# Order of DMA issues and of POOL's multiplications in a fused attention kernel

## What was changed

At tile 0 and tile 6 of a step the features of the next head are issued ahead of the rows; at tile 1 and tile 7 its values are. The stores of sums come last at tile 7. POOL joins before it multiplies rows. The threshold of a wait is written in another form with the same value.

```diff
                         if not (type(m) is int and m == 0):
-                            sp.wait_ge(chain_filled, MULS * (STEP * (m - 1) + (STEP if par else FREE)))
+                            sp.wait_ge(chain_filled, 3 * (MULS * STEP // 3 * m) if par else 2 * (MULS * STEP // 2 * m + MULS // 2 * (FREE - STEP)))
...
                             if tile == 0:
                                 store_feat(j, TILES - 1)
+                                load_head(2 * j + 1, j, 1)
                             else:
                                 store_feat(j + 1, tile - 1)
+                            if tile == 1:
+                                load_v(2 * j + 1, j, 1)
+                            if tile == 6:
+                                load_head(2 * j + 2, j + 1, 0)
+                            if tile == 7:
+                                load_v(2 * j + 2, j + 1, 0)
                             load_uv(*((j + 1, tile + 2) if tile + 2 < TILES else (j + 2, tile + 2 - TILES)))
-                            if tile == 0:
-                                load_head(2 * j + 1, j, 1)
-                            if tile == 1:
-                                if not first:
-                                    out_group(j - 1, 2)
-                                load_v(2 * j + 1, j, 1)
+                            if tile == 1 and not first:
+                                out_group(j - 1, 2)
                             if tile == 2:
                                 load_pows(2 * j + 2, 0)
                             if tile == 3:
                                 load_pows(2 * j + 2, 1)
                             if tile == 4:
                                 out_group(j, 0)
-                            if tile == 6:
-                                load_head(2 * j + 2, j + 1, 0)
                             if tile == 7:
+                                load_pows(2 * j + 3, 0)
                                 out_group(j, 1)
-                                load_v(2 * j + 2, j + 1, 0)
-                                load_pows(2 * j + 3, 0)
...
                                 complete(STEP * j + w - 1, w - 1)
+                            join(STEP * j + w + 1, w + 1)
                             if w % EVERY == 0:
                                 multiply(j + 1, w // EVERY)
-                            join(STEP * j + w + 1, w + 1)
```

## The program it belongs to

```python
diff = q[:, :, :, None, :] - k[:, :, None, :, :]
near0 = jnp.abs(diff) < 1e-08
safe = jnp.where(near0, jnp.float32(1.0), diff)
s = jnp.where(near0, R, jnp.sin(R * safe) / safe)
score = jnp.prod(s, axis=-1)
a4 = score ** 4
attn = a4 / (jnp.sum(a4, axis=-1, keepdims=True) + EPS)
out = jnp.einsum('bhqk,bhkd->bhqd', attn, v)
...
h = jnp.concatenate([h, txt], axis=1)
h = h + _L0_attn_ref(_layernorm(h, axis=-1), ...)
h = h + _L0_ffn_ref(_layernorm(h, axis=-1), ...)
```

## Where the time went without the edit

| what | value |
|---|---|
| time, median of 3 runs | 7408.15 us (7406.07 to 7412.08) |
| profiled execution: time, span | 7401.95 us, 7400.1 us |
| granted TensorE clock, mean | 0.876 |
| busy share PE, DVE, ACT, POOL | 75%, 79%, 59%, 63% |
| VectorE's products (L982), one | 949 ns and 947 ns, 2592 of each |
| POOL complete (L1022), multiply (L1005), join (L1016), one | 2151 ns, 2639 ns, 1842 ns |
| DMA, mean over the span | 154 GB/s |
| values `f_vv`, issue to landing, median | 14.8 us |
| first and last weighing (L773) starts at | 1104.2 us, 6752.8 us |

### Its profile

How to read it: one execution, slowest core, us unless ns; L and a number is a source line. 1 busy time by engine, 2 the same in 40 slices (tenths; PEclk the granted TensorE clock), 3 DMA queues, 4 the chain that set the end, 5 groups by cost and what they waited for, 6 DMA issues and landing times. The chain is left out here.

```text
span 7400.1 us, 98927 instructions
## 1 busy us (share of the span) xinstructions
PE 5546.7 (75%) x25873; PEld 2334.1 (32%) x25873; DVE 5855.0 (79%) x6424; ACT 4367.4 (59%) x5647; POOL 4672.6 (63%) x2209
## 2 busy tenths in 40 slices
PE   1101018888888888888888888888888888886887
PEld 1101003333333333333333333333333333332555
DVE  4234119999999999989999999999899999996444
ACT  3233117676777677667667676777677667764111
POOL 1122128787777778778777787787788777774000
PEclk6555559999999999999999999999999999997666
DMA  5776845555555555555555555555555555553010
GB/s 144 175 188 162 220 153 158 162 163 163 168 169 163 161 163 163 162 159 170 167 167 163 166 167 163 162 169 164 163 165 164 166 160 166 169 163 122 20 29 23
DMA packets 303806, 1140.45 MB, mean 154 GB/s; under 512 B 36941, under 2 KB 67892, under 8 KB 288756
## 3 DMA queue, kind: packets, MB, share of 16 engines
q1 hardware_dynamic: 303220, 1133.75, 52.0%
HBM read 797.41 MB, written 343.39 MB: 154 GB/s over the span
## 5 line engine op out<-in xcount | busy, mean ns | idle before, releaser
L756 PE MATMUL f_slots<-f_wq,f_wk 108*128 108x384 f16 x13828 | 3130.7, 336 | 517.1 <-DVE f_prod L982 271.8
L982 DVE SCALAR_TENSOR_TENSOR f_expo<-f_slots,f_expo 128x768 f32<-128x768 f32 x2592 | 2459.9, 949 | 386.4 <-PE f_slots L756 190.8
L982 DVE SCALAR_TENSOR_TENSOR f_prod<-f_slots,f_prod 128x768 f32<-128x768 f32 x2592 | 2454.6, 947 | 36.4 <-PE f_slots L756 33.0
L1022 POOL TENSOR_TENSOR f_prod<-f_prod,f_expo 128x768 f32<-128x768 f32 x864 | 1858.1, 2151 | 772.5 <-DVE f_prod L982 764.8
L756 PEld LDWEIGHTS f_slots<-f_wq,f_wk 108*128 108x128 f16 x13828 | 1055.5, 99 | 2763.1 <-DVE f_prod L982 1051.0
L1016 POOL TENSOR_TENSOR f_expo<-f_expo,f_last 128x768 f32<-128x768 f32 x865 | 1593.6, 1842 | 358.0 <-ACT f_last L875 351.6
L747 PE MATMUL f_slots<-f_ex 98*128 98x384 f16 x5190 | 1023.5, 334 | 141.5 <-DMA f_vv<-s_v 79.6
L875 ACT ACTIVATE f_last<-f_slots 128x768 f32<-128x768 f32 x865 | 701.9, 811 | 698.3 <-PE f_slots L756 696.0
L868 ACT ACTIVATE f_prod<-f_slots 128x768 f32<-128x768 f32 x865 | 699.5, 809 | 691.3 <-PE f_slots L756 691.3
L882 ACT ACTIVATE f_pow<-f_prod,f_r 128x768 f32<-128x768 f32 x864 | 802.9, 929 | 96.6 <-POOL f_prod L1022 96.6
L1005 POOL TENSOR_TENSOR f_uu<-f_uu,f_vb 128x1152 f32<-128x1152 f32 x297 | 783.8, 2639 | 72.7 <-DMA f_vb<-s_ktrig 52.3
(11 more groups left out here) (131 smaller groups left out, 3145.3 us busy)
## 6 DMA issues: line engine op xcount, KB each, us to landing
f_wq<-s_feat SPq DMA_DIRECT2D x195, 648.0 KB
f_wk<-s_feat SPq DMA_DIRECT2D x195, 648.0 KB
s_feat<-f_part SPq DMA_DIRECT2D x396, 288.0 KB, 5.3
f_uu<-s_qtrig SPq DMA_DIRECT2D x301, 216.0 KB
f_vb<-s_qtrig SPq DMA_DIRECT2D x301, 216.0 KB
f_uu<-s_ktrig SPq DMA_DIRECT2D x297, 216.0 KB
f_vb<-s_ktrig SPq DMA_DIRECT2D x297, 216.0 KB
f_odd<-s_qpows SPq DMA_DIRECT2D x66, 576.0 KB
```

Source lines behind the costliest of these rows:

```text
L756: mm = nc.tensor.matmul(slots[:, slot, k, 0:QC], wk[:, par, pair, kt], wq[:, par, pair, q], start=True, stop=True)
L982: nc.vector.scalar_tensor_tensor(limb, slots[:, CHAIN_SLOTS[c % 2], :, 0:QC], GNORM, limb, ALU.mult, ALU.mult).then_inc(chained, 1)
L1022: nc.gpsimd.tensor_tensor(prod[:, w % RING], prod[:, w % RING], expo[:, w % RING], ALU.mult).then_inc(completed, 1)
```

## On the chip

The kernel now needs 1.7% more time.

The change made the kernel slower: 7534.17 us (median, 7521.72 to 7539.11) against 7407.11 us of the kernel before on the same chip, a ratio of 1.0168 (95% interval 1.0150 to 1.0186), 127 us or 1.7% more. The profiled execution has a span of 7535.3 us, 135 us above that of before.

A forecast was written before the change was run, and what follows sets the result against it. The prediction took VectorE's chain of products to bound the loop, with its standstills to be won: 7408 less 88 for the join and 40 for the values gives 7280 us, range 7200 to 7375 us.

The forecast's parts named there:

- VectorE's chain sets the pace: Loop of 864 units, 6.54 us each: six VectorE products of 0.95 us a unit set pace; standstills can be won.
- The join ahead of the multiplication of rows: POOL, every third unit: join ends up to 2.6 us earlier, winning 2.8 us a step over 32 steps, 88 us.
- The values 4 to 5 us earlier: Queue, odd head's values: issued earlier, covering most of TensorE's 3 us waits, 79.6 us in all; about 40 us won.
- A later delivery of the even powers: POOL at unit 24: no term given; only said that VectorE's waits after the multiplication of even powers stay.
- The way to the other side: Rows of tile 2 late for POOL at unit 6, 5 us in 32 steps: about 7440 us; chance of slower 0.07.

The follow-up runs named there:

- the slowest experiment: Kernel before with only the next head's feature loads (load_head) moved ahead of the rows at tiles 0 and 6: 7725.76 us, ratio 1.0424.

## Afterwards

### Why the prediction was wrong

The main cause of the outcome: the change puts the loads of the next head's features, with the waits in front of them, ahead of loads of rows that could have gone at once. With the features put back behind the rows at both places, and all else of the change kept, the kernel took 7358.46 us; with them ahead, 7534.17 us. So this one move costs 176 us, and the rest of the change wins 47 us.

It costs at two places, about as much at each: with the features put back at the first tile of a step alone (tile 0) the kernel took 7431.17 us, at tile 6 alone 7445.63 us. Times within a step are means over 25 steps, counted from POOL's join of the step's first unit, which is unit 0 of 27.

The waits: at tile 0 the queue stood 14.4 us ahead of the features and not 5.8 us, at tile 6 5.6 us and not 0.5 us, with rows behind it that were free to go. In the two samples looked at the DMA engines fell to 36 and 51 GB/s meanwhile. All that follows in the queue is issued later: the powers that POOL wants at unit 24 at 153.1 us of a step and, with the features put back at both places, at 145.8 us. POOL stood 180.4 us for powers in the changed kernel, 99.4 us with the features put back and 49.7 us in the kernel before. When the waits and only one sixth of the features went ahead of the rows, 264 us stayed of the 320 us that moving the features costs in the kernel before.

The bytes: the rows issued at tile 0, now 17.6 us later and behind all of the 3.9 MB of the features, came late for POOL's multiplication at unit 6, 101.6 us in 25 waits. With one sixth of the features ahead there was no such wait, and none with the features put back at tile 0.

The steps of the prediction:

- That VectorE's chain sets the pace and its idle times are what can be won or lost: borne out. Over the six kernels that have the join first the time goes with the sum of the waits for DMA, from 99.4 us and 7358 us to 282.0 us and 7534 us, nearly 1 us of time for 1 us of wait.
- The join ahead of the multiplication of rows, 88 us (the 2.8 us a step that it was made of give 90 us in 32 steps): right way, term too large. Alone it won 32 us. The waits for the join fell from 149.9 to 111.3 us, but waits for TensorE rose from 183.0 to 266.5 us (229 to 385 waits). TensorE's own wait for values, which the faster chain reached sooner, grew by 33 us.
- The values 4 to 5 us earlier, 40 us won: the size was off. They were issued at 28.3 us of a step and not at 42.9 us, so 15 us earlier, and the 79.6 us of waits for them went to zero. But this is not a gain by itself. With the values moved at one tile only and POOL's join first, waits for values fell from 112.9 to 5.7 us against the join alone, those for even powers rose from 9.0 to 153.4 us, and the time rose from 7373 to 7392 us. The powers were issued at the same place of the step (148.8 and 148.2 us), but POOL came to them 4 us sooner. The prediction took the wait away and did not ask which delivery of the same queue would be wanted too soon next.
- A later delivery of the even powers stands in no term of the sum: it was put at nothing without a reason. The prediction names the even powers only to say that the waits of VectorE behind their multiplication stay. This step failed most: POOL's waits for these powers grew by 130.7 us in the changed kernel, 81.0 us of it by the features' move. The prediction counted which bytes stand ahead of the values; it did not count the time in which the queue stands in the features' waits, and it had no price for moving the features at tile 6.
- The way to the other side, the rows of tile 2, which are issued at tile 0, late for POOL at unit 6, 5 us in each of 32 steps, 7440 us: that happened, 101.6 us in 25 of 32 steps, 4.1 us each. It was given as the unlikely case though the prediction itself had the numbers for it: issued 17 us later (17.6 us in the traces), behind 3.9 MB. Its sum was off too: 160 us on top of 7408 less the 88 won, with the values still late, is 7480 us. It was also only one half of the loss: undoing it alone (features back at tile 0) brought 103 us and left the kernel at 7431 us.
- The threshold of the wait in its other form, left out of the sum: it has the same value, and every kernel of the experiments had it, the one that took 7358 us too.

The sum from what was measured, at 1 us of time for 1 us of wait: 152.7 us more waits for DMA, less what the join wins (32 us alone, 7 us of that in fewer DMA waits, so 25 us), is 128 us; measured were 127 us. So close a fit is partly luck, as the waits are those of one execution and the rate of 1 us for 1 us is only about right.

### What to carry to other kernels

In a queue that issues in program order, the place of a load is also the place of its waits. Before a load is moved ahead of others, read from the queue's timeline how long it stands for its semaphores; what follows is issued later by it, far down the step. In this kernel it paid to put loads that are free to go ahead of one that must wait, even though the waiting one is wanted sooner: going first did not make it ready.

A wait on a shared queue that is taken away may turn up at the next consumer of that queue, because that consumer comes to its own load sooner. Sum the waits of all consumers before and after, and take as gain only what the sum loses.

### What the runs showed of the hardware

A long wait was followed by a stretch at the lower clock. POOL's wait of 4.29 us for powers in the changed kernel ended at 3059.07 us; TensorE was busy 0.70 of the 4.40 us from 3059.0 us and 0.62 of the 3.70 us from 3063.4 us. The granted clock was 0.80 in the first of these, 0.50 (1.2 GHz of 2.4) from 3063.4 to 3071.0 us, 0.89 from 3071.0 to 3075.0 and 1.00 after it. What this adds to the time was not separated. Over the profiled executions the mean clock was 0.876 before, 0.863 in the changed kernel and 0.854 in the slowest experiment.

A single issue can take several us: in the kernel before, 10 to 20 us behind an issue of 3.9 MB of features, single issues of rows took 8.12 and 6.99 us, against 0.7 us for most. What holds them no view names; that much was still outstanding is a guess. The stores of features of 288 KB took 10.7 us to land after, 5.3 us before (medians).
